# Attention weights of each head's widest row block transposed by DMA instead of TensorE

**Trace summary.** The page is one execution under the profiler, slowest core; times in us unless marked ns, Lnnn a source line. Parts: engine busy times, 40 slices in busy tenths (PEclk is TensorE's granted clock), DMA queues, the critical chain, the costliest instruction groups (busy, mean ns, idle before and its releaser), DMA issues.

```text
span 1955.3 us, 31219 instructions; the slowest of 8 cores (1943.9 to 1955.3 us)
## 1 busy us (share of the span) xinstructions
PE 1895.8 (97%) x11209; PEld 1034.5 (53%) x11356; DVE 954.0 (49%) x1495; ACT 670.9 (34%) x1113; POOL 96.6 (5%) x162
## 2 busy tenths in 40 slices
PE   5999999999999999999999999999999999999998
PEld 2444447677686776767544444444444444444443
DVE  1334544777777776664444545453465433322222
ACT  1343535776776676666400000000122211110000
POOL 4000000000000000011000000001000000000000
PEclk9999999999999999999999999999999999999999
DMA  9978775777677764446966876675456523262211
GB/s 156 178 174 210 254 220 130 206 205 212 191 180 193 221 174 118 115 106 145 177 161 173 202 162 162 174 172 92 174 164 161 149 44 86 54 194 76 86 44 43
DMA packets 126753, 299.98 MB, mean 153 GB/s; under 512 B 59531, under 2 KB 73740, under 8 KB 111500
## 3 DMA queue, kind: packets, MB, share of 16 engines
q0 software_dynamic: 21728, 121.66, 30.4%
q1 hardware_dynamic: 104876, 176.32, 30.3%
HBM read 323.13 MB, written 37.75 MB: 185 GB/s over the span
## 4 chain that ended last, share of the span: by engine, by line
PE 80%; DMA 10%; DVE 4%; ACT 3%; issue 3%; POOL 0%; DVEq 0%; ACTq 0%; SPq 0%; POOLq 0%
PE ps_all L640 22%; PE ps_all L810 11%; PE ps_all L796 10%; PE ps_all L620 10%; PE ps_all L630 8%; PE ps_all L597 5%; DMA swst<-wupB 4%; PE ps_all L725 3%; PE ps_all L692 3%; PE ps_all L709 3%; DMA yb<-x_own 2%; PE ps_all L577 2%; ACT pp L906 1%; PE ps_all L783 1%; DMA swst<-wdnB 1%
## 5 line engine op out<-in xcount | busy, mean ns | idle before, releaser
L640 PE MATMUL ps_all<-membuf,sigT 128*128 128x512 bf16 x2003 | 442.6, 379 | 2.5 <-issue 0.2
L640 PEld LDWEIGHTS ps_all<-membuf,sigT 128*128 128x128 bf16 x2048 | 199.3, 98 | 236.0
L1078 DVE TENSOR_REDUCE nmax<-ps_all 128x1 f32<-128x256 f32 (+7 forms) x128 | 173.7, 1357 | 177.7 <-PE ps_all L695 177.6
L630 PE MATMUL ps_all<-vw,xTb 128*128 128x256 bf16 x2048 | 235.6, 274 | 0.3 <-ACT lsT L858 0.3
L620 PE MATMUL ps_all<-xTb,kw 128*128 128x512 bf16 x993 | 229.1, 381 | 1.8 <-issue 0.3
L796 PE MATMUL ps_all<-wup,xqT 128*128 128x512 fp8e4 x1024 | 223.0, 381 | 2.3 <-DMA wup<-wup 2.3
L810 PE MATMUL ps_all<-wdn,rqT 128*128 128x512 fp8e4 x1024 | 221.3, 379 | 1.1 <-DMA wdn<-wdn 1.1
L630 PEld LDWEIGHTS ps_all<-vw,xTb 128*128 128x128 bf16 x2048 | 198.3, 98 | 23.0 <-issue 0.5
L597 PE MATMUL ps_all<-xTb,wq 128*128 128x512 bf16 x879 | 195.9, 379 | 1.9 <-issue 1.4
L906 ACT ACTIVATE pp<-ps_all,nmax 128x256 bf16<-128x256 f32 (+7 forms) x128 | 156.5, 1222 | 73.8 <-DVE nmax L1078 72.9
L796 PEld LDWEIGHTS ps_all<-wup,xqT 128*128 128x128 bf16 x1024 | 100.5, 98 | 124.7 <-issue 5.0
(11 more groups left out here) (127 smaller groups left out, 1631.3 us busy)
## 6 DMA issues: line engine op xcount, KB each, us to landing
swst<-wupB SPq DMA_DIRECT2D x64, 512.0 KB, 5.1
swst<-wdnB SPq DMA_DIRECT2D x64, 512.0 KB, 7.3
wstB<-wupB SPq DMA_DIRECT2D x64, 512.0 KB, 6.1
membuf<-memB POOLq DMA_DIRECT2D x32, 1024.0 KB, 16.2
wstA<-wdnB SPq DMA_DIRECT2D x25, 1024.0 KB, 14.0
wq<-wqB POOLq DMA_DIRECT2D x16, 512.0 KB, 48.2
kw<-wkB POOLq DMA_DIRECT2D x8, 1024.0 KB, 12.2
vw<-wvB POOLq DMA_DIRECT2D x8, 1024.0 KB, 11.7
```

Of the source, the lines that this page charges most:

```text
L630: mm = t.matmul(dst[:, 0:256], xTb[:, c0 + dc * CH: c0 + dc * CH + 128], vw[:, dc * 256:(dc + 1) * 256], start=(dc == 0), stop=(dc == NCK ...
L640: mm = t.matmul(dst, sigT[dc][:, ss * 128:(ss + 1) * 128], membuf[i % 5][:, dc * 512:(dc + 1) * 512], start=(dc == 0), stop=(dc == NCK - 1))
L1078: v.tensor_reduce(nmax[:, c:c + 1], scores(step), AX.XY, ALU.max, negate=True).then_inc(mx_v, 1)
```

**Old kernel.**

| | before |
|---|---|
| time, median of 3 runs | 1955.72 us (1954.23 to 2007.58) |
| profiled execution: its time, span of its slowest core | 1956.81 us, 1955.3 us |
| TensorE matmul busy | 1895.8 us, 97% |
| VectorE busy | 954.0 us, 49% |
| ScalarE busy | 670.9 us, 34% |
| share of TensorE in the chain of waits that ended last | 80% |
| transposes of attention weights on TensorE (line 709) | 1152, 216 to 219 ns each, overlapping |
| copies of them by ScalarE (line 889) | 192, 148.1 us |
| wait of TensorE's transposes for VectorE's division | 1.7 us in all |

**Reference program.**

```python
q, k, v = x @ w_q.T, x @ w_k.T, x @ w_v.T
mem_out = _retrieve(q, memories, memory_norms)      # 4 memories of 2048 x 2048
# per head of 128 columns:
scores = einsum('bhqd,bhkd->bhqk', qh, kh) * 128 ** (-0.5)
scores = where(causal, scores, -1e9)
attn = softmax(scores, axis=-1)
local_out = einsum('bhqk,bhkd->bhqd', attn, vh)
g = sigmoid(gate)
a = (g * mem_out + (1 - g) * local_out) @ w_o.T
x = layernorm(x + a)
x = layernorm(x + ffn(x))     # ternary weights, 8-bit activations, relu squared, width 4096
```

**Patch.** The 16 transposes of the widest block of each head (`j = 7`) leave TensorE, and their two copies leave ScalarE. SyncE issues two transposing DMAs instead, each of 128x1024 in bf16, from `pp` straight into `pt`, once VectorE has divided. They stand in SyncE's program ahead of the stores and fetches of the next step. The output cell that needs them is made one step later, at step `8*h + 10` in place of `8*h + 9`. TensorE waits for `wide_in` ahead of that cell, and ScalarE ahead of the exponential that overwrites the source buffer, three steps on.

```diff
@@ -46,6 +46,15 @@
 SMALL = {3: ("w", 0, 0), 6: ("w", 0, 1), 86: ("w", 1, 0), 89: ("w", 1, 1)}
 
 
+def outputs_at(step):
+
+    if step >= 10 and step % 8 == 2:
+        return (step - 4) // 2
+    if step % 2 and step >= LAG and step % 8 != 1:
+        return (step - LAG) // 2
+    return None
+
+
 def cells_of(step):
 
     p, u = divmod(step, 16)
@@ -57,8 +66,8 @@
         made = [("r", (step - R0) // 8, (step - R0) % 8)]
     if step in SMALL:
         made.append(SMALL[step])
-    if step % 2 and step >= LAG:
-        made.append(("o", (step - LAG) // 2, 0))
+    if outputs_at(step) is not None:
+        made.append(("o", outputs_at(step), 0))
     return made
 
 
@@ -259,6 +268,7 @@
         s_mm, mx_v, p_s, n_v, tb_mm, pt_ev = (
             sem(n) for n in ("s_mm", "mx_v", "p_s", "n_v", "tb_mm", "pt_ev"))
         ac_mm, ac_ev = sem("ac_mm"), sem("ac_ev")
+        wide_in = sem("wide_in")
         g_sig, g_mm, g_v = (sem(n) for n in ("g_sig", "g_mm", "g_v"))
 
         sg_all = sem("sg_all")
@@ -329,7 +339,7 @@
         for step in range(NSTEP):
             blocks = 2 * (step % 8 + 1)
             first = piece_end[-1] if piece_end else 0
-            todo = [(s0, min(s0 + 8, blocks)) for s0 in range(0, blocks, 8)]
+            todo = [(s0, min(s0 + 8, blocks)) for s0 in range(0, blocks, 8)] if step % 8 != 7 else []
             pieces_of.append([(first + i, s0, s1) for i, (s0, s1) in enumerate(todo)])
             piece_end.append(first + len(todo))
 
@@ -510,7 +520,21 @@
             fetch_b(0)
             fetch_b(1)
             stored = 0
+            def wide_turned(h):
+
+                i = 4 * h + 3
+                sy.wait_ge(n_v, 8 * h + 8)
+                if i >= 2:
+                    sy.wait_ge(ac_mm, CELL["o", i - 2, 0] + 1)
+                dst = pt[i % 2][:].rearrange("p (b w c) -> p w b c", w=2, c=256)
+                src = pp[(8 * h + 7) % 3]
+                for w in range(2):
+                    sy.dma_start_transpose(dst[:, w, :, 128:256], src[:, w * 1024:(w + 1) * 1024]
+                                           ).then_inc(wide_in, 16)
+
             for step in range(NSTEP):
+                if step and step % 8 == 0:
+                    wide_turned(step // 8 - 1)
                 while stored < NH and HALF_STEPS[stored] == step:
                     store_b(stored)
                     if stored + 2 < NH:
@@ -524,6 +548,7 @@
                 sy.dma_start(wstA[i % 2][:], given.ap()[row * 128:(row + 1) * 128, col:col + 2048]
                              ).then_inc(wa_in[i % 2], 16)
 
+            wide_turned(15)
             sy.wait_ge(ac_mm, CELL["o", 63, 0] + 1)
             fetch_a(0)
             fetch_a(1)
@@ -698,7 +723,8 @@
 
             def weights_turned(step):
                 n = 128 * (step % 8 + 1)
-                t.wait_ge(n_v, step + 1)
+                if step % 8 != 7:
+                    t.wait_ge(n_v, step + 1)
                 for b, s0, s1 in pieces_of[step]:
                     if b >= 2:
                         t.wait_ge(pt_ev, b - 1)
@@ -715,6 +741,8 @@
                 h, two = divmod(i, 4)
                 p = h // 2
                 t.wait_ge(pt_ev, piece_end[2 * i + 1])
+                if two == 3:
+                    t.wait_ge(wide_in, 32 * (h + 1))
                 if h % 2 == 0:
                     t.wait_ge(ac_ev, ACT_CELL["v", p, 8 + 2 * two + 1] + 1)
                 dst = free_cell(("o", i, 0))
@@ -741,8 +769,8 @@
                         weight_scale(cell[1], cell[2])
                 if 1 <= step <= NSTEP:
                     weights_turned(step - 1)
-                if step % 2 and step >= LAG:
-                    outputs((step - LAG) // 2)
+                if outputs_at(step) is not None:
+                    outputs(outputs_at(step))
 
             def turned(oc):
 
@@ -894,8 +922,8 @@
                 p, u = divmod(step, 16)
                 if 2 <= step <= NSTEP + 1:
                     weights_taken(step - 2)
-                if step % 2 == 0 and step >= LAG + 1:
-                    taken(("o", (step - LAG - 1) // 2, 0))
+                if step and outputs_at(step - 1) is not None:
+                    taken(("o", outputs_at(step - 1), 0))
                 if p < NPAIR and u < 8:
                     taken(("v", p, u))
                 if step < NSTEP:
@@ -903,6 +931,8 @@
                     s.wait_ge(mx_v, step + 1)
                     if step >= 3:
                         s.wait_ge(tb_mm, piece_end[step - 3])
+                        if step % 8 == 2 and step > 8:
+                            s.wait_ge(wide_in, 32 * ((step - 3) // 8 + 1))
                     s.activation(pp[step % 3][:, 0:2 * n].rearrange("p (w c) -> p w c", w=2), scores(step), AF.Exp,
                                  bias=nmax[:, step % 4:step % 4 + 1], accum_out=den[:, step % 4:step % 4 + 1]
                                  ).then_inc(p_s, 1)
```

**Effect.** The edit cost 4.1% of the run time.

| | before | changed |
|---|---|---|
| time, median of 4 | 1955.55 us | 2039.56 us |
| ratio | | 1.0414, 95% interval 1.0399 to 1.0430 |
| span of the slowest core in the profiled execution | 1955.3 us | 2036.2 us |
| TensorE busy | 1895.8 us | 1894.2 us |
| ScalarE busy | 670.9 us | 639.9 us |

The change makes the kernel 84 us slower by these medians. Ratios leave out the executions that are slow with the cores of one die at a lower granted clock (here 2300.98 us, one of the changed kernel's four; further on 2029.8 and 2196.6 us, two of the four with memory loads 2 to 4 held back), and by the ratio the loss is 81 us. From the page of the changed kernel: its span, the chain of waits that ended last, and the two groups that now wait for the transposed weights (line 753 makes the attention outputs, line 936 the exponentials).

The account below looks back on a forecast made before the run. TensorE's own instructions were taken to bound the kernel between 330 and 960 us. From 1955.7 us, 17 us saved and some 5 us given back by late transposes made 1944 us, range 1936 to 1992 us.

Parts of the forecast that it names:

- TensorE bounds the stage, and 17 us of its work go: Between 330 and 960 us: TensorE busy 619.2 of 630 us; 16 widest steps give at most 17 us.
- 1.06 expected: In the widest step read: removing its 16 transposes takes 1.06 us from TensorE.
- Two transposes need 4 to 7 us when the queues are calm: At each widest step: two transposing DMAs need about 4 to 7 us in calm queues.
- Most transposes fit into the 11 us: From weights ready (711.6) to ScalarE's overwrite (722.62): most fit, some late by one or two us, giving back some 5 us.
- The last head, beside the memory loads, is in the 5 us: Last head's transposes, beside the memory loads: their cost was counted within the some 5 us given back in all.
- The rival: 16 heads: transposes like the 23.3 us case hold SyncE's queue, TensorE stalls about 5 us each, 2019 us; over 2% slower: 0.21.

**Why the prediction was wrong.**

The prediction was 1944 us; the kernel took 2039.6 us, 84 us more than before instead of 12 less. The main cause: GpSimd's bulk loads are in flight when the transposing DMAs are issued, and the transposes land only when those loads end. In head 14 that was 48 us after issue, where a transpose lands in 3.3 us with no load beside it. In the last three heads TensorE waits for them directly: with the change in these heads alone the kernel took 2021.3 us, and TensorE waited 54.9 us for the transposes in three waits. That part was shown by moving the loads alone: with the sigma and memory loads (GpSimd's loads for the memory retrieval) held back until the transposes of heads 13 and 14 had landed the kernel took 2006.2 us, and with the later memory loads held back for head 15 as well 1975.8 and 1984.0 us, about what the change costs in heads 0 to 12 alone (1981.5 us). The 25 us of heads 0 to 12 are explained from the trace only.

Point by point:

- *TensorE bounds the stage, and 17 us of its work go.* Right. TensorE's time in transposes of attention weights fell from 85.5 to 68.6 us. From head 12 to 13 the head got 0.9 us cheaper (41.0 to 40.1 us), against 1.06 expected. TensorE's busy time as a whole fell by 1.6 us only, since other groups took longer, the output matmuls above all (73.8 to 79.9 us). After the 40 us wait 16 of these took 3.36 us where they took 1.80 in the kernel before. After the waits of 1 to 3 us in the run with heads 0 to 12 alone they mostly took 1.80 still (five of six), so what makes up the whole 15 us isn't known.
- *Two transposes need 4 to 7 us when the queues are calm.* Right, at its lower end. With the loads held back each landed 3.2 us after its own issue at the median, and the second is issued 1.3 us after the first: some 4.5 us for both, an estimate from these two.
- *Most transposes fit into the 11 us between the division and ScalarE's exponential three steps on, and some are late by one or two, 5 us in all.* This is the step that failed, and it has three faults. First, beside the loads a pair needs 8 to 13 us from its first issue in heads 0 to 12, not 4 to 7 and a little more: each lands some 8 us after its own issue, and the second is issued 2 to 4 us late. With the change in these heads alone ScalarE waited for them 12 times, 30.4 us in all, and TensorE 8 times, 11.6 us. Second, the margin was that of one consumer. SyncE's program was held for 5 to 8 us by the issue of each pair, and the store and fetches behind them went out about 6 us late; the waits for those fetches grew from 12.7 to 100.4 us between 330 and 760 us (VectorE 11.0 to 61.5, ScalarE 1.7 to 38.9), and through the two engines TensorE waited 20.5 us, against 1.5 before. Third, the queue ahead was left out. In heads 0 to 8 SyncE's own fetch of weights to be summed stands in front of the transposes, slowed by the load; the kernel before had it too, issued at 336.5 us and landing after 11.8. In the run with heads 0 to 12 alone the stretch from head 10 to head 13, with loads beside the transposes but no such fetch, got 2.6 us shorter than before; the stretch from head 0 to head 10 got 31 longer.
- *The last head, beside the memory loads, is in the 5 us.* The size was off, and the place. The loads met head 14, not 15: 48 us to land, 39.9 us of TensorE idle; and the sigma loads met head 13, 11.5 us. The trace of before had it. GpSimd issued the eight memory parts here, between the maximum and the division of head 14's widest block, whose exponential began at 913.2:

```profile
914.80 4.52 POOL L382 DMA_DIRECT2D membuf<-memB  x8 [27.71 <-PE ps_all L630]
```

  I took the collision from one head in the middle and a mean DMA share of 0.67; in the 50 us of head 14's wait the share was 1.01.
- *The rival: the transposes behave like the slowest one seen before (23.3 us), hold SyncE's queue and its fetches, and TensorE stalls by 5 us in each of 16 heads, 2019 us.* It named the right kind of thing, and its time was 20 us short. But the heads aren't alike: 13 of them cost 25 us alone and 3 cost 65, and that its time came near is in part luck.

What the two runs that got slower add: in heads 0 to 12 the loss couldn't be removed by order. With the key and value loads held back as well the kernel took 2026.0 us instead of 2006.2; the rows show the loads taking turns with SyncE's stores and fetches in place of the transposes. With SyncE's store and fetches in front of the transposes, in heads 0 to 12 alone, it took 2008.1 instead of 1981.5, since the transposes then come late to TensorE (40.0 us of waits instead of 11.6). In heads 0 to 9 the time around each widest step is already used by a 1 MB load that takes about 12 us and by SyncE's own fetches, and both orders that were tried pushed something into a wait. Three things stay open. How the 25 us would divide between SyncE's held issue, the fetch ahead and the shared DMA engines was isolated by no run. No run moved the fetches of weights to be summed away from the transposes, which would tell their part from that of the summing work, which ends with them at head 10; and none issued the transposes from another engine's queue. And no run was made with GpSimd's loads cut into smaller packets, which would test the turns by themselves; that the turns are one for one is read from packet counts (953 to 940 in 40 us, 109 to 115 in 6), not from an experiment.

**What to carry to other kernels.**

Before work is moved from a busy engine to DMA, list what every queue has in flight at each of its instances, the last ones above all: a mean DMA share of 0.67 hid three instances out of 16 that cost 65 us. In both places where the transposes, with their many small packets, ran beside 8 MB of loads, they landed only about when the loads ended (48 us after issue in head 14, 31 in head 15 once the loads had been moved there), so ask what can be issued later; here the loads could wait, and that was worth about 60 us. And count the margin for what stands ahead of the new DMA and behind it in its issuing queue, too, not only for its own consumer, and for the last DMA of a group from the first one's issue.

**What the runs showed of the hardware.**

- Turns are taken by packets, not by bytes. Beside GpSimd's loads of up to 8 KB a packet, 256-byte transposing packets got 3 to 4% of the moved bytes (0.24 of 7.13 MB in 40 us) but half of the packets. A transpose of 256 KB in head 14 landed in 3.3 us without a load beside it and in 48 us beside eight loads of 1 MB. The Trainium skill, page "Advanced Engine Details and Errata", section "X-Bar Transpose (TRN2)", says that "TRN2 transpose DMAs are as fast as regular DMAs". Without a load the trace doesn't contradict it: a plain 512 KB fetch alone landed in 3.4 us. No plain DMA ran under head 14's load, so the 48 us are no such comparison; at the 0.67 us a turn counted there, 512 KB in 4 KB packets would need 8 turns an engine where the pair of transposes needed 132 (an estimate).
- The issue of a transpose isn't cheap for its engine. SyncE was taken for 1.2 to 1.4 us by most of those with no load beside them, 1.3 to 6.7 us by each in heads 0 to 12 of the changed kernel, 5 to 8 us by a pair there, and 44 us by one in head 14; a plain DMA took 0.33 to 0.5 us in most cases.
- A long stall can cost more than its length. In the changed kernel the granted clock was 0.63 over head 14's wait, at the lower level (0.50, that is 1.2 GHz) in the 4 us after it, and at 0.96 afterwards; TensorE had been idle for 39.9 us (length, busy time by engine, clock, DMA share, GB/s):

```profile
955.00:1005.00 50.00, 10.68 (x58) 5.22 (x57) 4.12 (x9) 2.55 (x8) 1.96 (x4) 0.63 1.01 178
1005.00:1009.00 4.00, 3.33 (x17) 2.41 (x18) 0.48 (x1) 1.84 (x4) 0.00 (x0) 0.50 0.02 4
1009.00:1013.00 4.00, 4.00 (x21) 1.81 (x19) 1.77 (x3) 1.59 (x3) 0.00 (x0) 0.96 0.00 0
```
